# Scores in column groups of 32, two groups' products in one PSUM bank, and single score banks in an attention without maximum

## What was changed

Each score matmul of 128 key columns becomes four of 32 columns, each writing 32 partitions of the bank. The stacks of a5 grow from 54 to 66 rows, the new ones zero in the keys. The value columns grow from 16 to 32: even groups fill the first 16, odd groups the last 16, the others stay zero, and two groups in a row add into one bank, so the copy, the transposes and the division come once for two steps. a5 uses six single score banks and exponentials of 512 columns in place of three pairs and 1,024. The banks that the following phases take over are listed by a new helper.

```diff
-    VW = 16
+    VW = 2 * 16
...
-        self.WIDE = 1 if self.with_max else 2
-        self.PER = GH // self.WIDE
+        self.PER = GH
         self.UNITS = self.PER * NT
...
+        self.PAD = 0 if self.with_max else 12
+        self.rows = self.max_at + 2 if self.with_max else rows + self.PAD
...
-                if c == 2 and s - self.LAG >= 1:
+                if c == 2 and s - self.LAG >= 1 and (s - self.LAG) % 2 == 0:
                     uses.append(("ctx", s - self.LAG - 1))
...
         g = m % self.buf.SLOTS
-        for j in range(self.WIDE):
-            h = self.WIDE * part + j
-            last = pe.matmul(self.ps_s[i % self.PAIRS][:, j, :], self.buf.k_stack[g][0:self.rows, h, c * P:(c + 1) * P],
+        for r in range(0, P, 32):
+            last = pe.matmul(self.ps_s[i % self.PAIRS][r:r + 32, :], self.buf.k_stack[g][0:self.rows, h, c * P + r:c * P + r + 32],
                              self.buf.q_stack[g][0:self.rows, h, :], start=True, stop=True)
         last.then_inc(self.scores_done, 1)
...
-            wait_ge(pe, self.ctxT_ready, m)
+            wait_ge(pe, self.ctxT_ready, m // 2)
...
-                             self.buf.probs[(NT * m + c) % self.buf.PROBS][:, h, :], start=(c == 0), stop=(c == NT - 1))
+                             self.buf.probs[(NT * m + c) % self.buf.PROBS][:, h, :], start=(c == 0 and m % 2 == 0), stop=(c == NT - 1 and m % 2 == 1))
...
-            if c == 2 and m >= 1:
+            if c == 2 and m >= 1 and m % 2 == 0:
                 self.turn_ctx(pe, m - 1)
...
-            act.activation(self.buf.probs[(NT * m + c) % self.buf.PROBS][:, self.WIDE * part:self.WIDE * (part + 1), :],
-                           self.ps_s[i % self.PAIRS], ACT.Exp).then_inc(self.exp_done, 1)
+            act.activation(self.buf.probs[(NT * m + c) % self.buf.PROBS][:, h, :], self.ps_s[i % self.PAIRS], ACT.Exp).then_inc(self.exp_done, 1)
...
-        dve.tensor_tensor(self.sv.ctx[:, tiles_of(b), g * GW:(g + 1) * GW].rearrange("p t (h d) -> p t h d", h=GH),
-                          raw[:, :, :, 0:DH], over(inv[:, :, :], P, NT, GH, DH), ALU.mult).then_inc(self.bank_free, 1)
+        for u in range(2):
+            first = (g - 1 + u) * GW
+            last = dve.tensor_tensor(self.sv.ctx[:, tiles_of(b), first:first + GW].rearrange("p t (h d) -> p t h d", h=GH),
+                                     raw[:, :, :, u, 0:DH], over(inv[:, :, :, u], P, NT, GH, DH), ALU.mult)
+        last.then_inc(self.bank_free, 1)
...
-        second = Attention(nc, sv, "a5", buf, psum, ((4, 6, 0), 2, (3,)), l1a_loads(sv), rows=6 * DH + 6, before=between)
+        second = Attention(nc, sv, "a5", buf, psum, ((4, 5, 6, 7, 0, 1), 2, (3,)), l1a_loads(sv), rows=6 * DH + 6, before=between)
```

More of the change, by code:

```diff
@@ L901, in __init__ @@
         ffn = self.ffn = Experts(nc, sv, f"{tag}_f", norm)
-        self.place = (before.ring_place(("max", NB * NG - 1)), before.scores[0], before.ring_place(("ctx", NB * NG - 3)),
-                      before.ring_place(("ctx", NB * NG - 2)), before.ring_place(("ctx", NB * NG - 1)), before.scores[1], before.scores[2], before.pv_place)
+        free = [before.ring_place(use) for use in before.last_uses]
+        self.place = (free[0], before.scores[0], free[1], free[2], free[3], before.scores[1], before.scores[2], before.pv_place)
         prep = self.prep = PrepareDistance(nc, sv, f"{tag}_p", norm2, psum[:, self.place[7], :], before)
@@ L1199, in __init__ @@
         self.bo_added, self.stored = nc.alloc_semaphore(f"{tag}_bo_added"), nc.alloc_semaphore(f"{tag}_stored")
-        self.place = (before.ring_place(("max", NB * NG - 1)), before.ring_place(("ctx", NB * NG - 2)), before.ring_place(("ctx", NB * NG - 3)),
-                      before.scores[0], before.scores[1], before.scores[2], before.pv_place, before.ring_place(("ctx", NB * NG - 1)))
+        free = [before.ring_place(use) for use in before.last_uses]
+        self.place = (free[0], free[2], free[1], before.scores[0], before.scores[1], before.scores[2], before.pv_place, free[3])
         banks = self.banks = Banks(nc, tag, 8, (
@@ L1292, in __init__ @@
         self.ctxT = [sb(f"ctxT{u}", [P, T]) for u in range(2)]
-        self.inv = [sb(f"inv{u}", [P, NT, GH]) for u in range(2)]
+        self.inv = [sb(f"inv{u}", [P, NT, GH, 2]) for u in range(2)]
         self.prepared = nc.alloc_semaphore(f"{tag}_prepared")
@@ L1302, in set_up @@
         for u in range(2):
-            last = pool.memset(self.v_ones[u][:, :, :, DH:DH + 1], 1.0)
+            last = pool.memset(self.v_ones[u][:, :, :, 16 * u + DH:16 * u + DH + 1], 1.0)
         last.then_inc(self.prepared, 1)
@@ L1319, in __init__ @@
         self.LAG = 2 if self.with_max else 0
-        self.WIDE = 1 if self.with_max else 2
-        self.PER = GH // self.WIDE
+        self.PER = GH
         self.UNITS = self.PER * NT
         self.max_at = 64 + first
-        self.rows = self.max_at + 2 if self.with_max else rows
+        self.PAD = 0 if self.with_max else 12
+        self.rows = self.max_at + 2 if self.with_max else rows + self.PAD
         self.scores, self.pv_place, self.ring = places
         self.PAIRS, self.BANKS = len(self.scores), len(self.ring)
-        self.ps_s = [psum[:, i:i + self.WIDE, :] for i in self.scores]
+        self.ps_s = [psum[:, i, :] for i in self.scores]
         self.ps_pv = psum[:, self.pv_place, :]
@@ L1337, in sem @@
             return nc.alloc_semaphore(f"{tag}_{name}")
+        self.zeroed = sem("zeroed")
         self.bank_zeroed, self.filled, self.loaded = sem("bank_zeroed"), [sem(f"filled{u}") for u in range(buf.SLOTS)], [sem(f"loaded{u}") for u in range(buf.SLOTS)]
@@ L1357, in __init__ @@
         self.nth = {use: r for r, use in enumerate(uses)}
+        self.last_uses = uses[-self.BANKS:]
     def ring_place(self, use):
@@ L1367, in bank_done @@
         elif place == self.pv_place:
-            eng.wait_ge(self.ctxT_ready, self.N)
+            eng.wait_ge(self.ctxT_ready, self.N // 2)
         else:
@@ L1420, in copy_v @@
             self.before.values_ready(pool, b)
-        pool.tensor_copy(self.buf.v_ones[n % 2][:, :, :, 0:DH],
+        pool.tensor_copy(self.buf.v_ones[n % 2][:, :, :, 16 * (n % 2):16 * (n % 2) + DH],
                          self.sv.vtok[:, tiles_of(b), g * GW:(g + 1) * GW].rearrange("p t (h d) -> p t h d", h=GH)).then_inc(self.v_copied, 1)
@@ L1445, in unit @@
     def unit(self, pe, m, v):
-        c, part = divmod(v, self.PER)
+        c, h = divmod(v, self.PER)
         i = self.UNITS * m + v
@@ L1449, in unit @@
         if i < self.PAIRS and self.before is not None:
-            for j in range(self.WIDE):
-                self.before.bank_done(pe, self.scores[i] + j)
+            self.before.bank_done(pe, self.scores[i])
         g = m % self.buf.SLOTS
-        for j in range(self.WIDE):
-            h = self.WIDE * part + j
-            last = pe.matmul(self.ps_s[i % self.PAIRS][:, j, :], self.buf.k_stack[g][0:self.rows, h, c * P:(c + 1) * P],
+        for r in range(0, P, 32):
+            last = pe.matmul(self.ps_s[i % self.PAIRS][r:r + 32, :], self.buf.k_stack[g][0:self.rows, h, c * P + r:c * P + r + 32],
                              self.buf.q_stack[g][0:self.rows, h, :], start=True, stop=True)
@@ L1475, in pv @@
             last = pe.matmul(self.ps_pv[32 * h:32 * h + self.buf.VW, :], self.buf.v_ones[m % 2][:, c, h, :],
-                             self.buf.probs[(NT * m + c) % self.buf.PROBS][:, h, :], start=(c == 0), stop=(c == NT - 1))
+                             self.buf.probs[(NT * m + c) % self.buf.PROBS][:, h, :], start=(c == 0 and m % 2 == 0), stop=(c == NT - 1 and m % 2 == 1))
         last.then_inc(self.pv_done, 1)
     def turn_ctx(self, pe, m):
-        pe.wait_ge(self.ctxT_ready, m + 1)
+        pe.wait_ge(self.ctxT_ready, m // 2 + 1)
         to = self.bank(pe, ("ctx", m))
         for t in range(NT):
-            last = pe.transpose(to[:, t * P:(t + 1) * P], self.buf.ctxT[m % 2][:, t * P:(t + 1) * P], self.sv.ident[:, :])
+            last = pe.transpose(to[:, t * P:(t + 1) * P], self.buf.ctxT[m // 2 % 2][:, t * P:(t + 1) * P], self.sv.ident[:, :])
         last.then_inc(self.bank_full, 1)
@@ L1531, in evacuate @@
         eng.wait_ge(self.pv_done, NT * m + NT)
-        if m >= 2:
-            eng.wait_ge(self.bank_full, self.nth["ctx", m - 2] + 1)
+        if m >= 4:
+            eng.wait_ge(self.bank_full, self.nth["ctx", m - 4] + 1)
         if self.with_max:
-            copied = eng.activation(self.buf.ctxT[m % 2][:, :], self.ps_pv[:, :], ACT.Copy)
+            copied = eng.activation(self.buf.ctxT[m // 2 % 2][:, :], self.ps_pv[:, :], ACT.Copy)
         else:
-            copied = eng.tensor_copy(self.buf.ctxT[m % 2][:, :], self.ps_pv[:, :])
+            copied = eng.tensor_copy(self.buf.ctxT[m // 2 % 2][:, :], self.ps_pv[:, :])
         copied.then_inc(self.ctxT_ready, 1)
@@ L1542, in scalar @@
             i = self.UNITS * m + v
-            c, part = divmod(v, self.PER)
```

(28 more changed lines are left out.)

## What the kernel has to compute

```python
# attention of layer 0 ("a3"): softplus magnitudes with rotary angles
scores = jnp.einsum('bhsd,bhtd->bhst', q_embed, k_embed) / D ** 0.5
out = jnp.einsum('bhst,bhtd->bhsd', jax.nn.softmax(scores, axis=-1), v)
# distance attention of layer 1 ("a5"): every score is <= 0
squared_dist = sq_norm - 2.0 * dot + sq_norm.transpose(0, 1, 3, 2)
attn = jax.nn.softmax(-squared_dist * inv_sqrt_dk, axis=-1)
context_q = jnp.einsum('bhst,bhtk->bhsk', attn, Q)
# gated attention of layer 1 ("a7"): a Gaussian window is added
scores = jnp.einsum('bhqd,bhkd->bhqk', q, k) / jnp.sqrt(jnp.float32(D)) + G
ctx = jnp.einsum('bhqk,bhkd->bhqd', jax.nn.softmax(scores, axis=-1), v)
```

## Baseline

| what | value |
|---|---|
| time, median of 3 runs | 1962.37 us (1939.16 to 1966.72) |
| the profiled execution | 1958.81 us, span 1957.0 us, mean granted clock 0.912 |
| PE, DVE, ACT busy over the span | 87%, 65%, 67% |
| 620 to 760 us (a3, clock 1.00): PE, DVE, ACT busy | 139.27, 130.43, 111.66 of 140 us |
| 1080 to 1200 us (a5, clock 1.00): PE, DVE, ACT busy | 120.00, 18.07, 111.09 of 120 us |
| 1600 to 1750 us (a7, clock 1.00): PE, DVE, ACT busy | 149.22, 139.82, 119.10 of 150 us |
| 970 to 1010 us (start of a5, clock 0.50): PE busy | 40.00 of 40 us |

### One profiled run, no edit

How to read it: one execution, slowest core, us unless ns; L and a number is a source line. 1 busy time by engine, 2 the same in 40 slices (tenths; PEclk the granted TensorE clock), 3 DMA queues, 4 the chain that set the end, 5 groups by cost and what they waited for, 6 DMA issues and landing times. The chain is left out here.

```text
span 1957.0 us, 30448 instructions
## 1 busy us (share of the span) xinstructions
PE 1703.2 (87%) x10142; PEld 725.4 (37%) x10142; DVE 1265.4 (65%) x2594; ACT 1319.0 (67%) x2222; POOL 347.9 (18%) x634
## 2 busy tenths in 40 slices
PE   7899976745999999978699999777764999999988
PEld 4666655620222222257222222245430222222256
DVE  4777786887999999745201111135556999999833
ACT  5555543971778777756459999656652878778863
POOL 4324223421000000033100000023321000000143
PEclk9998986975999999989759999889875999999999
DMA  4000000144222222100211111001233112212101
GB/s 116 1 1 1 1 1 1 49 148 127 67 75 75 67 73 75 37 1 25 80 38 53 50 50 50 8 17 56 73 91 90 53 53 58 60 53 55 38 7 38
DMA packets 114591, 98.49 MB, mean 50 GB/s; under 512 B 25866, under 2 KB 104516, under 8 KB 114436
## 3 DMA queue, kind: packets, MB, share of 16 engines
q1 hardware_dynamic: 112636, 95.61, 17.2%
q10 hardware_dynamic: 1800, 0.92, 0.2%
HBM read 64.34 MB, written 32.11 MB: 49 GB/s over the span
## 5 line engine op out<-in xcount | busy, mean ns | idle before, releaser
L1547 ACT ACTIVATE m_probs<-m_psum 128x512 f32<-128x512 f32 (+1 forms) x768 | 525.5, 740 | 167.1 <-PE m_psum L1455 156.8
L1547 ACT ACTIVATE e_probs<-e_psum 128x512 f32<-128x512 f32 x512 | 277.6, 599 | 93.6 <-PE e_psum L1455 84.4
L1587 DVE TENSOR_REDUCE a_minus_max<-e_psum 128x1 f32<-128x512 f32 x512 | 317.3, 683 | 24.6 <-PE e_psum L1464 24.5
L1587 DVE TENSOR_REDUCE a_minus_max<-m_psum 128x1 f32<-128x512 f32 x512 | 317.3, 683 | 23.7 <-PE m_psum L1464 23.6
L1455 PE MATMUL m_psum<-m_q_stack,m_k_stack 114*128 114x512 bf16 (+1 forms) x1024 | 301.6, 398 | 10.4 <-DMA m_k_stack<-n_parts 8.3
L1475 PE MATMUL m_psum<-m_probs,m_v_ones 128*16 128x512 f32 x2048 | 283.4, 622 | 1.4 <-ACT m_probs L1547 1.2
L1455 PEld LDWEIGHTS m_psum<-m_q_stack,m_k_stack 114*128 114x128 bf16 (+1 forms) x1024 | 72.7, 98 | 258.1 <-ACT m_probs L1547 150.3
L1455 PE MATMUL e_psum<-e_q_stack,e_k_stack 126*128 126x512 bf16 x512 | 156.0, 387 | 2.1 <-ACT e_probs L1547 2.1
L1475 PE MATMUL e_psum<-e_probs,e_v_ones 128*16 128x512 f32 x1024 | 136.6, 597 | 0.9 <-POOL e_v_ones L1421 0.7
L1428 POOL CAST a_max_parts<-a_minus_max 128x16 bf16<-128x16 f32 x64 | 12.7, 198 | 681.4 <-DVE a_minus_max L1587 681.4
L1464 PE MATMUL m_psum<-m_k_stack,m_q_stack 48*128 48x512 bf16 x512 | 100.1, 401 | 35.3 <-DMA m_k_stack<-polar_k 34.7
(11 more groups left out here) (392 smaller groups left out, 2809.7 us busy)
## 6 DMA issues: line engine op xcount, KB each, us to landing
polar_q<-d_p_q_parts SPq DMA_DIRECT2D x24, 256.0 KB, 3.1
polar_k<-d_p_k_parts SPq DMA_DIRECT2D x24, 256.0 KB, 3.2
m_q_stack<-polar_q SPq DMA_DIRECT2D x64, 96.0 KB
m_q_stack<-dist_parts SPq DMA_DIRECT2D x192, 32.0 KB
m_k_stack<-dist_parts SPq DMA_DIRECT2D x192, 32.0 KB
gate_parts<-d_p_curve_parts SPq DMA_DIRECT2D x24, 256.0 KB, 3.0
m_k_stack<-polar_k SPq DMA_DIRECT2D x62, 96.0 KB
e_q_stack<-gate_parts SPq DMA_DIRECT2D x64, 72.0 KB
```

Of the source, the lines that this page charges most:

```text
L1547: act.activation(self.buf.probs[(NT * m + c) % self.buf.PROBS][:, self.WIDE * part:self.WIDE * (part + 1), :], self.ps_s[i % self.PAIRS], ...
L1587: dve.tensor_reduce(self.minus_max[n % 2][:, k:k + 1], ps[:, :], AX.X, ALU.max, negate=True).then_inc(self.bank_free, 1)
```

## Expected

TensorE set the pace in all three attentions; after the change VectorE would limit those with maximum and ScalarE a5. Sum: 1962 - 45 + 12 - 5 = 1924 us, 8 times in 10 between 1880 and 1965.

## On the chip

Run time went down by 2.9%.

The changed kernel takes 1899.61 us (median; 1896.67 to 1905.48) against 1961.91 us for the kernel before beside it: a ratio of 0.9708, interval 0.9629 to 0.9787. The profiled execution took 1896.67 us, span 1894.9 us, mean granted clock 0.921. In some later comparisons a few disturbed runs lie in the medians and are left out of the ratios, so the ratios decide.

A forecast was written before the change was run, and what follows sets the result against it.

The forecast's parts named there:

- Borders between blocks: TensorE in a3: each block pays some 0.12 us where tile shape changes; two of four changes go, 1.0 us a step.
- The two attentions with maximum: VectorE then stands in TensorE's way: a step ends near 10.6 us, 0.7 less; 64 steps give 45 us.
- VectorE's own work: Attentions with maximum: reductions 9.9 us a step, 10.5 with other work, 10.4 with fewer divisions.
- the wait left between the two engines: Attentions with maximum: no separate term; TensorE about 10.1 and VectorE 10.4 us a step, yet a step near 10.6.
- Exponentials of 512 columns: ScalarE in a5 goes from 7.8 to 16 x 0.54 = 8.7 us a step and sets the pace; 12 us back.
- The clock of a5: The stretch at half clock, where TensorE binds, gains a little, about 5 us.
- The forecast's slower case: a5: TensorE idles about a fifth, clock falls to 1.2 GHz, some 14 us a step, near 2075 us; slower 0.09.
- the pace of a5: a5: ScalarE sets the pace in place of TensorE, 0.4 us more a step, 32 steps, 12 us back.

## Looking back

### Why the prediction was right in its direction and wrong in the terms of its sum

The forecast was 1924 us (1880 to 1965), faster by over 2% at even odds; 1899.6 us was measured, a ratio of 0.9708 (0.9629 to 0.9787). The main cause of the gain is that scores and products of an attention now occupy TensorE in the same shape, groups of 32 columns on 66 to 128 rows, so that short blocks follow each other without the cost of a change. With the scores alone put back to 128 columns and all else kept, the kernel took 1959.5 us, ratio 1.0008 (0.9967 to 1.005): nothing of the gain was left. Of what it lost, 29 us lie in the two attentions with maximum (a3 and a7), where the clock rose as early as in the changed kernel.

**Borders between blocks: right.** The prediction said that a block pays about 0.12 us where the shape changes on the array, and that two of four such borders a chunk would go. From the start of a block to the start of the next, the scores ahead of the products fell from 0.53 to 0.44 us and the products from 0.99 to 0.86 (the prediction worked this 0.86 out as four times 0.21, which is 0.84). That the shape counts, and not the number of columns alone, is shown in the distance attention (a5): column groups on 54 rows beside products on 128 rows still took 0.97 and 1.00 us a block at 2.4 GHz, while on 66 rows the products took 0.89 us and ScalarE set the pace, 7.9 us a step. Products of 16 value columns, each head in its own group of 32, behaved like those of 32 (0.86 us). Where between 54 and 66 rows the border goes, no run shows. The Trainium skill's page "TensorEngine Tiling (Array Packing)", section "Key Properties", says that changing the tiling mode drains the engine. The traces agree, with 0.09 to 0.13 us a border at full clock.

**The two attentions with maximum: right in mechanism, too large.** The forecast was 45 us from 64 steps, 0.7 us each. The traces show 16.0 and 16.2 us, 32 in all, and 10.8 us a step (207 exponentials of 16 a step in 140 us) where 10.6 was forecast. As forecast VectorE is now the limit: busy for 135.41 of 140 us, its reductions still at 129.2 / 208 = 0.62 us. VectorE's own work came out as forecast, 10.5 us a step against 10.4. The term that was mis-sized is the wait left between the two engines, some 0.35 us a step where 0.2 was allowed. It is seen in the block of four score tiles, which wait for VectorE's reductions: it took 0.71 us where it had taken 0.61, so the chunk shrank by 0.11 us and not by 0.24. The halved copies, transposes and divisions earned their part: with every group turned by itself the kernel took 1914.0 us, 14 us more.

**Exponentials of 512 columns: price too high.** The forecast gave ScalarE 0.54 us for each in a5, 8.7 us a step and 12 us lost. That price was taken from the attention with maximum, where ScalarE waits between exponentials and most show their full length. Back to back in a5 they ran at 100.3 / 203 = 0.494 us, 7.9 us a step, less than the 8.3 us of TensorE before. So ScalarE does set the pace, as forecast, but at a gain. The direction of the price was right: with 1,024 columns restored in a5 alone the kernel took 1887.9 us, 12 us less, so this part of the change costs something.

**The clock of a5: the step that failed.** The forecast kept the stretch at half clock and gave it 5 us; in fact it shrank from some 56 us behind the first score to some 5. Before, 30 exponentials of 1,024 columns, 3.75 steps, filled the 54 us from 962 to 1016 us; at the 8.3 us a step of full clock they would take 31. That is about 23 of the 38 us that a5 gained between the two profiled executions, and the rest is its pace. The forecast's slower case, a clock that falls because TensorE idles a fifth of a5, did not occur: the clock was 1.00 from 1050 to 1150 us. A slow a5 came in another way, when the padding was left out: 2034.6 us, with a5 at 404.6 us, half clock for 314 us, and TensorE shown busy throughout.

In seven traces half clock at the start of a5 lasted 56, 100 and 314 us in the three kernels whose scores and products differ in shape (scores of 54 rows by 128 columns, 66 by 128, 54 by 32), and 5 to 7 us in the four in which they agree (66 rows by 32 columns). Wide values, merged groups and single banks did not decide it, and padded rows without column groups, or column groups without padded rows, did not bring the early rise. So in a5 the early rise went with column groups and padding together. Three things keep this from being shown as the cause.

First, a change of shape does not by itself hold the clock down. At the start of a3 of the kernel before, blocks of 114 by 128, 48 by 128 and 128 by 16 alternate, and the clock rose some 7 us after the first scores at 479.6 us:

```profile
480.00:490.00 10.00, 10.00 (x43) 1.56 (x41) 8.14 (x15) 6.50 (x12) 0.65 (x3) 0.67 0.13 38
490.00:500.00 10.00, 9.88 (x66) 2.33 (x66) 9.25 (x17) 8.12 (x16) 0.65 (x3) 1.00 0.30 82
```

Second, each length is of one profiled execution, and the clock varies between executions of one kernel. Of 20 executions of the kernel before that were timed beside the variants, three took 1938.9 to 1942.6 us at a mean clock of 0.923 or 0.924; the other 17 took 1950.0 to 1966.5 us at 0.906 to 0.919. By an estimate from span and mean clock, the fastest spent 2 x 0.076 x 1937 = 294 us at half clock and the profiled one 2 x 0.088 x 1957 = 344 us: 50 us less, as much as half clock at the start of a5 shrank. No trace shows where, so an early rise in the old kernel too is not excluded, and the 23 us are not shown to be the change's in every execution. By the same estimate the 100 us, read with the scores put back to 128 columns, are of an execution with 27 to 55 us more half clock than the six others of that kernel that count in its ratio, so their distance from the 56 us may be chance. The long stretch with 54 rows by 32 columns is firm: all four executions of that kernel had a mean clock of 0.845 to 0.858.

Third, what in the chip makes the clock rise is not shown. The borders in the two attentions with maximum do not depend on this: there both kernels run at full clock but for the first some 25 us.

**Memsets: left out of the sum.** Padding the keys of a5 takes twelve memsets of 0.91 us in a row on VectorE, 14 us where four took 4. They lie in the chain of the distance phase, and the stretch from the last tile of a3 to the first score of a5 grew by 12.9 us. With one memset a slot the kernel took 1885.6 us, 14 us less, and the stretch shrank to 142.9 us. The change was described with its padding, but the prediction put the filling of it at nothing, without a reason.

The sum, before to after in span: -16.0 (a3), +12.9 (memsets), -38.0 (a5), -16.2 (a7), about -5 elsewhere, -62.1 in all. Against the terms of the forecast, the attentions with maximum gave 13 us less and the memsets cost 13 us, while the pace of a5 came out 27 us better (a gain of 15 where a loss of 12 was forecast) and the clock 18 us better. No term came out at its size; that the total was missed by only 24 us is in part luck, as these errors pull opposite ways.

### What to carry to other kernels

Where two kinds of matmul alternate in short blocks, read start to start in the timeline what each block costs beyond its streaming; if they can be given the same column groups, and rows enough that the border goes (here 66 beside 128, by padding with rows that add nothing), that cost goes. In the profiled executions here, a5 also left half clock some 50 us earlier. Make the change whole: column groups without the padding were 4% slower than the old kernel. Price an instruction at the pace it has when it sets the pace, not where it waits, and ask on whose chain any new setup work lands.

### What was not expected of the hardware

In a5, with scores of 54 rows by 32 columns beside products on 128 rows, TensorE was shown busy for 290 of 290 us and stayed at 1.2 GHz all the while; with 66 rows in place of 54, the same column groups were granted 2.4 GHz within 7 us. The Trainium skill's page "TensorE: Matmul & The Clock Gate", section "What's actually happening", says that the throttled state is the default and that activity releases it. In these traces the busy share of the profile did not tell when.

A memset of 1,024 float32 elements took 0.91 us on 2 partitions, on 32 and on 66: splitting one by partitions multiplies its cost.

Four matmuls of 32 weight columns side by side took no more than one of 128 did, each streaming 512 bf16 columns, with four times as many weight loads: ahead of the score tiles two heads took 0.54 us either way.
